# Attention and soft mixture of experts on 8 cores: loads issued in turn, new queue orders, and the last down product in plain 32-bit

**Profiler page.** How to read it: one execution, slowest core, us unless ns; L and a number is a source line. 1 busy time by engine, 2 the same in 40 slices (tenths; PEclk the granted TensorE clock), 3 DMA queues, 4 the chain that set the end, 5 groups by cost and what they waited for, 6 DMA issues and landing times.

```text
span 173.9 us, 3635 instructions; the slowest of 8 cores (171.1 to 173.9 us)
## 1 busy us (share of the span) xinstructions
PE 160.5 (92%) x1140; PEld 134.2 (77%) x1140; DVE 94.1 (54%) x210; ACT 89.4 (51%) x220; POOL 65.9 (38%) x75
## 2 busy tenths in 40 slices
PE   5199999999999997999999999999999999999952
PEld 4154785865998445458999999998999999999941
DVE  0027567658514769990645535575257545575442
ACT  3044546375545195787763365546454655546510
POOL 1058037993911100005532033455055533555320
PEclk9999999999999999999999999999999999999999
DMA  4999479600058990000028999989877997500001
GB/s 57 224 313 319 138 229 250 252 0 2 4 164 297 303 319 6 2 4 0 2 60 308 277 302 275 342 272 317 218 271 280 288 316 267 209 0 4 0 0 53
DMA packets 4305, 30.19 MB, mean 174 GB/s; under 512 B 496, under 2 KB 1120, under 8 KB 2112
## 3 DMA queue, kind: packets, MB, share of 16 engines
q1 hardware_dynamic: 4000, 29.45, 53.6%
q10 hardware_dynamic: 288, 0.52, 1.4%
HBM read 29.74 MB, written 0.23 MB: 172 GB/s over the span
## 4 chain that ended last, share of the span: by engine, by line
PE 85%; DVE 5%; DMA 4%; issue 3%; ACT 2%; DVEq 0%; ACTq 0%
PE banks L489 33%; PE banks L308 7%; PE banks L310 7%; PE banks L309 7%; PE banks L440 4%; DMA w_raw<-in_Wk 4%; PE banks L366 4%; PE banks L528 3%; PE banks L399 3%; PE banks L462 3%; PE banks L331 3%; PE banks L412 3%; PE banks L350 2%; PE banks L423 1%; PE banks L455 1%
## 5 line engine op out<-in xcount | busy, mean ns | idle before, releaser
L1181 POOL TENSOR_TENSOR down_halves<-weights_raw,down_halves 128x512 fp32r<-128x512 f32 x32 | 40.6, 1290 | 68.6 <-ACT down_halves L640 68.6
L489 PEld LDWEIGHTS banks<-slots,weights_raw 128*128 128x128 f32 x512 | 59.4, 192 | 1.6 <-issue 0.8
L489 PE MATMUL banks<-slots,weights_raw 128*128 128x128 f32 x512 | 59.8, 275 | 0.1
L1009 DVE SCALAR_TENSOR_TENSOR hidden<-banks,col_in,gate 128x128 f32<-128x128 f32 x64 | 18.0, 344 | 33.8 <-PE banks L489 29.9
L732 ACT ACTIVATE gate<-banks,col_in 128x128 f32<-128x128 f32 x64 | 18.2, 368 | 20.3 <-PE banks L489 20.3
L838 DVE TENSOR_TENSOR hidden_lo<-hidden,hidden_hi 128x512 fp32r<-128x512 f32 x16 | 21.9, 1367 | 2.3 <-ACT hidden_hi L640 1.2
L308 PE MATMUL banks<-down_halves,hidden_hi 128*128 128x256 f32 x64 | 19.4, 303 | 1.2 <-DVE hidden_lo L838 1.2
L640 ACT ACTIVATE hidden_hi<-hidden 128x512 fp32r<-128x512 f32 x16 | 10.1, 629 | 16.8 <-DVE hidden L1009 16.8
L310 PE MATMUL banks<-down_halves,hidden_lo 128*128 128x256 f32 x64 | 18.0, 282 | 0.0
L309 PE MATMUL banks<-down_halves,hidden_hi 128*128 128x256 f32 x64 | 18.0, 282 | 0.0
L640 ACT ACTIVATE down_halves<-weights_raw 128x1024 fp32r<-128x1024 f32 x16 | 17.1, 1067 | 0.0
(11 more groups left out here) (119 smaller groups left out, 225.2 us busy)
## 6 DMA issues: line engine op xcount, KB each, us to landing
weights_raw<-in_experts SPq DMA_DIRECT2D x16, 1536.0 KB, 8.9
se_in<-in_slot_embeds SPq DMA_DIRECT2D x1, 1024.0 KB, 13.9
w_raw<-in_Wk ACTq DMA_DIRECT2D x2, 256.0 KB, 7.4
Wq_s<-in_Wq SPq DMA_DIRECT2D x1, 512.0 KB, 8.9
w_raw<-in_Wv SPq DMA_DIRECT2D x1, 512.0 KB, 11.8
Wo_s<-in_Wo SPq DMA_DIRECT2D x1, 512.0 KB, 15.0
ctxT<-in_ctxT SPq DMA_DIRECT2D x2, 188.0 KB, 6.9
ctxT<-in_ctxT SPq DMA_DIRECT2D x1, 376.0 KB, 10.0
```

The lines of the kernel that those rows point to most:

```text
L489: mm = pe.matmul(dst[:, f * R:f * R + R], wraw[:, e % RING, first:first + P], expert_slots(c, e), start=c == 0, stop=c == DC - 1)
L1009: done = dve.scalar_tensor_tensor(out=hid[:, e % 2, f, :], in0=bank(GATE_UP_BANKS[UP])[:, f * R:f * R + R], scalar=bias_of(e, UP, f), in1= ...
L1181: done = pool.tensor_tensor(wd[:, e % DOWN_RING, 1, part], source, raw(wd[:, e % DOWN_RING, 0, part]), ALU.subtract)
```

**Timings so far.**

- time, median of 3 runs: 175.87 us (175.66 to 176.92)
- the profiled execution's own time: 175.46 us
- its span on the slowest core: 173.9 us
- TensorE (PE) busy: 160.5 us, 92%
- VectorE, ScalarE, GpSimd busy: 94.1, 89.4, 65.9 us
- chain that ended last: PE 85%, VectorE 5%, DMA 4%, issue 3%, ScalarE 2%
- DMA: 30.19 MB, mean 174 GB/s over the span

**Reference program.**

```python
def _L0_xattn_ref(x, context, Wq, Wk, Wv, Wo, bo):   # 8 heads of 64
    q = split_heads(x @ Wq)
    k = split_heads(context @ Wk)
    v = split_heads(context @ Wv)
    sim = jnp.einsum('bhid,bhjd->bhij', q, k) * scale
    attn = jax.nn.softmax(sim, axis=-1)
    out = jnp.einsum('bhij,bhjd->bhid', attn, v)
    return out.transpose(0, 2, 1, 3).reshape(...) @ Wo + bo

def _L0_ffn_ref(x, ...):                              # 16 experts, 64 slots each, F = 512
    x = _layernorm(x, norm_g, norm_b)
    se = _layernorm(slot_embeds, slot_g, slot_b) * scale
    logits = jnp.einsum('bnd,esd->bnes', x, se)
    dispatch = jax.nn.softmax(logits, axis=1)
    combine = jax.nn.softmax(logits.reshape(x.shape[0], x.shape[1], -1), axis=-1)
    slots = jnp.einsum('bnd,bnes->besd', x, dispatch)
    gate = jax.nn.gelu(jnp.einsum('besd,edf->besf', slots, Wg) + bg[None, :, None, :], approximate=False)
    up = jnp.einsum('besd,edf->besf', slots, Wu) + bu[None, :, None, :]
    eout = jnp.einsum('besf,efo->beso', gate * up, Wd) + bd[None, :, None, :]
    return jnp.einsum('bns,bso->bno', combine, eout.reshape(...))

x = x + _L0_xattn_ref(_layernorm(x, axis=-1), ctx_1024, Wq, Wk, Wv, Wo, bo)
x = x + _L0_ffn_ref(_layernorm(x, axis=-1), ...)
```

**Change tried.**

- Loads: ahead stand only one half of the context of item 0, x, and one half of Wk. The second half of the context waits until TensorE has done three of its warm-up transposes, the second half of Wk stands behind ScalarE's first activation, and each later load of the first stage is issued once an earlier one has landed.
- TensorE does 14 warm-up transposes instead of 10. The first keys take all four products of half 0, then all four of half 1 (four banks are used instead of three).
- The queues of all engines and the order of banks in `TURNS` are rewritten for attention and routing. Several moves and splits change their engine (`weight_lo(WK)` and `context_lo(0)` from GpSimd to VectorE, `context_lo(1)` the other way).
- v of item 1 and the keys share memory with buffers of later stages.
- The last expert's down product is four plain 32-bit matmuls on `hid` and the raw weights; its splits and their waits are left out.
- From expert 4 on, ScalarE makes the high half of the down weights of the next expert behind `output_first`, instead of that of the same expert ahead of `hidden_hi`. VectorE makes `hidden_lo` of an expert ahead of `output_second` of the one before it.

The diff, without most of the reordered lists:

```diff
@@ -105,22 +105,23 @@
     xT = at("xT", [P, DC, B * N], place(2) + 8064)
     probs = [at(f"probs{b}", [N, H, M], place(3 + b)) for b in range(B)]
     ww = [at(f"w{w}_halves", [P, 2, DC, INNER], down_at + 8192 * w, F32R) for w in range(2)]
-    v = [at("v0", [MK, MT, INNER], down_at + 16384), own("v1", [MK, MT, INNER])]
+    eo_at_byte, comb_at, cmb_at = room(B * 3 * D * 4), room(B * (ES + S) * 4), room(B * EP * N * 4)
+    v = [at("v0", [MK, MT, INNER], down_at + 16384), at("v1", [MK, MT, INNER], eo_at_byte)]
     pT = [at(f"pT{i}", [MK, MT, H // 2, N], slots_at + i * 5376) for i in range(3)]
     cT_hi = [at(f"ctxT{b}_hi", [P, DC, MP], hidden_at + b * 6016, F32R) for b in range(B)]
     cT_lo = [at(f"ctxT{b}_lo", [P, DC, MP], hidden_at + b * 6016 + 3008, F32R) for b in range(B)]
     qT = at("qT", [P, IC, B * N], hidden_at + 12032)
-    kT = [own(f"kT{b}", [P, IC, MP]) for b in range(B)]
+    kT = [at("kT0", [P, IC, MP], comb_at), at("kT1", [P, IC, MP], cmb_at)]
     aT = [own(f"aT{b}", [P, IC, N]) for b in range(B)]
 
-    comb = own("logits_combine", [N, B, ES + S])
-    cmb = own("combineT", [P, B, EP, N])
+    comb = at("logits_combine", [N, B, ES + S], comb_at)
+    cmb = at("combineT", [P, B, EP, N], cmb_at)
     seT = own("seT", [P, DC, ES])
     dispT = [own(f"dispT{b}", [P, ST, N]) for b in range(B)]
     disp_at = top[0]
     disp = own("dispatch", [N, B, ES])
     x_in = at("x_in", [N, B, D], disp_at + ES * 4)
-    eo = own("expert_out", [P, B, 3, D])
+    eo = at("expert_out", [P, B, 3, D], eo_at_byte)
     acc = own("acc", [N, B, D])
     x2 = own("x2", [N, B, D])
     x2T = own("x2T", [P, B, DC, N])
...
@@ -180,27 +181,27 @@
 
 
     TURNS = (
-        ("k", 0, 0, 4), ("k", 0, 1, 5), ("k", 0, 2, 6), ("k", 0, 3, 4), ("q", 0, 0, 6), ("q", 0, 1, 4),
-        ("k", 1, 2, 6), ("v", 1, 0, 4), ("k", 1, 0, 6), ("v", 0, 1, 4), ("v", 0, 0, 6), ("k", 1, 3, 4),
-        ("k", 1, 1, 6), ("p", 0, 1, 4), ("p", 0, 2, 6), ("p", 0, 0, 5), ("v", 1, 2, 6), ("v", 1, 1, 5),
...
@@ -261,15 +262,21 @@
 
     @block.sync
     def _(sp):
-        for c in range(DC):
-            sp.dma_start(cT[0][:, c, :], ctxT[0, :, c, :]).then_inc(s_ctx_in[c], 16)
-            if c == 0:
-                sp.dma_start(x_in[:], x).then_inc(s_x_in, 16)
+        sp.dma_start(cT[0][:, 0, :], ctxT[0, :, 0, :]).then_inc(s_ctx_in[0], 16)
+        sp.dma_start(x_in[:], x).then_inc(s_x_in, 16)
+
+        sp.wait_ge(s_warm, 1)
+        sp.dma_start(cT[0][:, 1, :], ctxT[0, :, 1, :]).then_inc(s_ctx_in[1], 16)
+        sp.wait_ge(s_ctx_in[0], 16)
         sp.dma_start(Wq_s[:], Wq).then_inc(s_q_in, 16)
+        sp.wait_ge(s_x_in, 16)
         sp.dma_start(cT[1][:], ctxT[1]).then_inc(s_ctx1_in, 16)
+        sp.wait_ge(s_ctx_in[1], 16)
         sp.dma_start(w_s[WV][:], Wv).then_inc(s_v_in, 16)
         sp.dma_start(col_in[:], cols_in).then_inc(s_cols_in, 16)
+        sp.wait_ge(s_q_in, 16)
         sp.dma_start(se_in[:], slot_embeds).then_inc(s_se_in, 16)
+        sp.wait_ge(s_ctx1_in, 16)
         sp.dma_start(Wo_s[:], Wo).then_inc(s_o_in, 16)
         sp.dma_start(row_in[:], rows).then_inc(s_rows_in, 16)
         sp.dma_start(bd_in[:], bd).then_inc(s_bd_in, 16)
@@ -301,13 +308,13 @@
 
     @block.tensor
     def _(pe):
-        def product(dst, terms):
+        def product(dst, terms, first=True, last=True):
 
             end = len(terms) - 1
             for i, (l_hi, l_lo, r_hi, r_lo) in enumerate(terms):
-                pe.matmul(dst, l_hi, r_hi, start=i == 0, stop=False)
+                pe.matmul(dst, l_hi, r_hi, start=first and i == 0, stop=False)
                 pe.matmul(dst, l_hi, r_lo, start=False, stop=False)
-                mm = pe.matmul(dst, l_lo, r_hi, start=False, stop=i == end)
+                mm = pe.matmul(dst, l_lo, r_hi, start=False, stop=last and i == end)
             return mm
 
         def take_turn(*product):
@@ -319,8 +326,10 @@
 
         def warm_up(times):
             pe.wait_ge(s_ident, 2)
-            for _ in range(times):
-                pe.transpose(bank(X_BANK)[:, 0:P], ident[:], ident[:])
+            for i in range(times):
+                mm = pe.transpose(bank(X_BANK)[:, 0:P], ident[:], ident[:])
+                if i == 2:
+                    mm.then_inc(s_warm, 1)
 
         def first_keys(c, i):
 
@@ -491,13 +500,24 @@
             mm.then_inc((s_gate_t, s_up_t)[w], 1)
 
         def down(e):
-            pe.wait_ge(s_wd_lo, e + 1)
-            pe.wait_ge(s_h_lo, e + 1)
+            if e < E - 1:
+                pe.wait_ge(s_wd_lo, e + 1)
+                pe.wait_ge(s_h_lo, e + 1)
+            else:
+                pe.wait_ge(s_hid, e + 1)
             if e < 2:
                 for t in [t[:3] for t in TURNS if t[3] == DOWN_BANKS[e]][-1:]:
                     pe.wait_ge(*moved(*t))
             for b in range(B):
                 need(pe, s_eo[b], e - 1)
+            if e == E - 1:
+
+                for f in range(FC):
+                    first = 2 * PIECE + f * D
+                    mm = pe.matmul(bank(DOWN_BANKS[e % 2])[:, 0:D], hid[:, e % 2, f, :],
+                                   wraw[:, e % RING, first:first + D], start=f == 0, stop=f == FC - 1)
+                mm.then_inc(s_dn_t, 1)
+                return
             product(bank(DOWN_BANKS[e % 2])[:, 0:D], [
                 (h_hi[:, e % 2, f, :], h_lo[:, e % 2, f, :])
                 + tuple(wd[:, e % DOWN_RING, i, f * D:f * D + D] for i in range(2)) for f in range(FC)]
...
@@ -528,60 +548,60 @@
             pe.matmul(bank(OUT_BANKS[b], N)[:, 0:D], cmb[:, b, k, :], eo[:, b, 2 if wrap else k % 2, :],
                       start=k == 0, stop=k == WRAP).then_inc(s_cb[b], 1)
 
-        warm_up(10)
+        warm_up(14)
         first_keys(0, 0)
         first_keys(0, 1)
         first_keys(0, 2)
+        first_keys(0, 3)
         first_keys(1, 0)
         first_keys(1, 1)
         first_keys(1, 2)
-        first_keys(0, 3)
+        first_keys(1, 3)
         transpose_x()
-        first_keys(1, 3)
         project_q(0)
         project_q(1)
+        project_k(0)
         scores(0, 0)
+        project_k(3)
+        scores(0, 1)
+        project_k(1)
+        project_v(1, 2)
+        scores(0, 2)
         project_k(2)
-        project_v(1, 0)
-        project_k(0)
-        scores(0, 1)
-        scores(0, 2)
+        project_v(0, 0)
         project_v(0, 1)
...
-        attend_values(1, 1)
-        transpose_embeddings(1)
-        transpose_embeddings(2)
-        transpose_x2(0)
         project_out(1, 1)
         route_logits(0, 0)
         route_logits(0, 1)
@@ -593,23 +613,23 @@
         transpose_logits(1, 0)
         transpose_dispatch(0, 0)
         transpose_combine(0, 1)
+        transpose_logits(1, 1)
         transpose_combine(0, 0)
         gather_slots(0, 0)
         gather_slots(0, 1)
         transpose_dispatch(0, 1)
-        transpose_logits(1, 1)
         transpose_dispatch(1, 0)
         gather_slots(0, 2)
         gather_slots(0, 3)
         gather_slots(1, 0)
         gather_slots(1, 1)
         transpose_dispatch(1, 1)
+        transpose_combine(1, 1)
         transpose_combine(1, 0)
-        transpose_combine(1, 1)
         project_hidden(0, GATE)
-        project_hidden(0, UP)
         gather_slots(1, 2)
         gather_slots(1, 3)
+        project_hidden(0, UP)
         project_hidden(1, GATE)
         project_hidden(1, UP)
         down(0)
...
@@ -754,81 +774,78 @@
             need(act, s_cb[0], e // 2 - 1)
             copy(eo_at(e, 0), bank(DOWN_BANKS[e % 2])[rows_of(e, 0), 0:D]).then_inc(s_eo[0], 1)
 
-        for c in range(DC):
-            act.dma_start(w_s[WK][:, c, :], Wk[:, c, :]).then_inc(s_k_in[c], 16)
+        act.dma_start(w_s[WK][:, 0, :], Wk[:, 0, :]).then_inc(s_k_in[0], 16)
         act.wait_ge(s_const, 1)
         act.activation(spare[:], minus_half[:, 0:1], ACT.Exp)
+        act.dma_start(w_s[WK][:, 1, :], Wk[:, 1, :]).then_inc(s_k_in[1], 16)
+        context_hi(0)
         weight_hi(WK)
-        context_hi(0)
-        move_keys(0, 1)
+        move_keys(0, 0)
         context_hi(1)
         move_x()
-        move_keys(0, 3)
         weight_hi(WV)
         move_queries(0)
         move_queries(1)
+        move_keys(1, 0)
...
         hidden_hi(0)
         hidden_gate(1)
         hidden_hi(1)
+        down_hi(3)
         output_first(0)
-        down_hi(3)
         hidden_gate(2)
         hidden_hi(2)
         output_first(1)
         hidden_gate(3)
         hidden_hi(3)
         output_first(2)
+        down_hi(4)
         for e in range(4, E):
             hidden_gate(e)
-            down_hi(e)
-            hidden_hi(e)
+            if e < E - 1:
+                hidden_hi(e)
             output_first(e - 1)
+            if e + 1 < E - 1:
+                down_hi(e + 1)
 
         output_first(E - 1)
 
...
@@ -1021,49 +1038,54 @@
             dve.tensor_copy(eo_at(e, 1), bank(DOWN_BANKS[e % 2])[rows_of(e, 1), 0:D]).then_inc(s_eo[1], 1)
 
         statistics_x()
-        move_keys(0, 0)
```

(164 more changed lines are left out.)

**Predicted.** The prediction took TensorE to bound the kernel almost throughout, with gains only where it stands still: 175.87 - 2.0 (start) - 0.2 (middle) - 1.0 (end) = 172.7 us, range 170.9 to 174.7.

**Effect.** Slower: a run takes 10.8% more time than it did.

The changed kernel takes 195.56 us (median of 4 runs, 194.96 to 195.86), the kernel before 176.39 us beside it (4 runs, 175.66 to 177.41): ratio 1.108, 95% interval 1.097 to 1.120. The profiled execution took 195.27 us. In all four executions some cores ran at a granted clock (the share of the full rate at which TensorE may run) near 0.84 on average and the others near 1.00; which cores these were changed from one execution to the next.

The account below looks back on a forecast made before the run.

Parts of the forecast that it names:

- The step that failed: Expert loop, 82 to 160 us: TensorE busy for all 78.00 us at full granted clock, so time comes only from its idle places.
- The start: First key product: needing only half of Wk and of the context, it begins near 6.1 us instead of 8.14; 2.0 us gained.
- The middle: Wait on the routing softmax, TensorE idle 1.06 us of the 8 us from 62 us: new orders gain 0.2 us.
- The end: Last down product: without waiting for low hidden values it starts near 166.1 us instead of 167.41; end 1.0 us sooner.
- The loop: Expert loop: halving the down weights an expert ahead on ScalarE buys nothing, as TensorE waits for no one.

**Why the prediction was wrong.**

The prediction was 172.7 us: 2.0 us gained at the start, 0.2 in the middle, 1.0 at the end, from 175.87. Measured were 195.56 us. The step that failed stands at its beginning. It took the full granted clock of TensorE in the expert loop (78.00 us of busy time at 1.00 in the kernel before) as given after the change too, and concluded that time can only come from three places where TensorE stands still. The clock is a fourth place, and it was put at nothing: no term of the sum, and no rival, spoke of the four more warm-up transposes. The runs showed 0.81 in its place on two to six cores, worth 22.3 us.

**The main cause.** Four more warm-up transposes at the start, 14 instead of 10, bring TensorE's granted clock down to 0.81 on two to six of the eight cores, from about 12 us to 171 to 173 us. On such a core an expert takes 6.40 us instead of 5.43, and the core ends at 190 to 194 us. With 10 transposes in place of 14 and the whole rest of the change left in, the kernel took 173.25 us (ratio to before 0.983, 0.977 to 0.990): 22.3 us less. The old kernel with 20 transposes and nothing else changed took 196.98 us; with 14, two executions of ten took 197 us, so that in the old kernel 14 are seldom enough. All 48 executions with 10 transposes, of four kernels, stayed at or below 177.53 us. On one chip the low clock came in 6 of 16 executions with 14 transposes and in none of 33 with 10; on a second chip in 5 of 5 with 20 and in none of 11 with 10. So the low clock goes with the warm-up, not with the chip or the hour.

**How the warm-up gets there.** After 10 transposes (2.37 us of work) the first key products begin at 0.63 us a record on every core. That is the pace of the lower of TensorE's two levels (1.2 GHz): on core 7 of the changed kernel the same records are 0.63 us apart where the granted clock in the profile's rows reads 0.50. After 14 unbroken ones (3.22 us) some cores run them at 0.33 us, the upper level (2.4 GHz), from the first one on. In the profiled executions with 14 or 20 transposes (four kernels) at least one core had gone over to the upper level before 7 us; in those with 10 (four kernels) none did before 8 us. Ten transposes of which seven came late, so that the keys followed 0.35 us behind, left the pace at 0.63 us and the kernel at 173.13 us. So it is the length of the warm-up, not its nearness to the keys; whether the total or the absence of a pause counts was not separated.

Early upper cores aren't enough by themselves: the old kernel with 14 had some in an execution that took 175.89 us without any core at 0.81. But the cores fall in pairs (0 and 1, 2 and 3, and so on), and in every fall that a trace holds, both cores of the pair had been early by the recorded changes of their clocks. In the four profiled executions with 14 or 20 transposes both cores of nine pairs reached the upper level before 7.1 us, and five of these pairs fell; of the other seven pairs none did. So in the changed kernel core 4, early at 5.1 us, stayed at 1.00 beside core 5, which was late (13.2 us), while cores 0 and 1 (5.8 and 5.6 us) and cores 6 and 7 (5.1 and 4.8 us) fell. That the early upper level is the trigger and not merely something that comes along with it is inferred; no run separated them. Why four of the nine early pairs did not fall is open, and so is what in the new orders makes the fall more frequent.

**Pairs, not a die.** The Trainium skill, "TensorE: Matmul & The Clock Gate", Part 1 (The HAM clock gate), describes a peak-current limiter that takes a whole die to 13/16 of the clock once a third core on it runs dense matmuls, within about 5 to 20 us, and holds it while the load lasts. The level agrees with these traces (0.81). The condition doesn't: the old kernel ran dense matmuls on all eight cores for 78 us at 1.00, and in the changed kernel pairs of cores fell (0 and 1, 6 and 7), not a die. Nor does the hold, taken die by die: in the changed kernel with all loads issued at once the four cores of one die got 1.00 back near 172.5 us and kept TensorE busy at it for 14 of the 15 us from 173 to 188 us. What had ended by then was the work of the other die (168.3 to 171.4 us). In every profiled fall the clock came back at 170.7 to 173.1 us, when the undisturbed cores were done or nearly so; that their end is what brings it back is inferred, as the time from fall to return (158.5 to 161.2 us) hardly varied.

**Without the four transposes** the kernel took 173.25 us, a gain of 2.7 us on the 175.99 beside it where 3.2 were forecast. That the total is near is in part luck: the three parts, read from one profiled execution of each kernel, came out at 0.6, 0.8 and 1.1 us instead of 2.0, 0.2 and 1.0.

**The start, 2.0 us forecast: mis-sized.** The forecast took the slowest core of one execution, whose first key product began at 8.14 us; the eight cores began at 5.63 to 8.14 us, median 6.60. With the new loads and 10 transposes they begin at 5.11 to 7.38 us, median 6.00: 0.6 us. The old kernel with the new loads alone took 175.35 us against 175.99 (ratio 0.996, 0.992 to 1.001). A price read from one core was what its own loads happened to cost. The forecast also took the four products of half 0 for four records, 2.2 to 2.5 us; a product is two records, so they are eight and take longer, which leaves the second halves more time to land.

**The middle, 0.2 us forecast: right in sign, too small.** With 10 transposes the last expert's gate product begins at 157.52 us (median of the cores), before at 158.88: 1.4 us earlier, of which 0.6 is the start. Some 0.8 us is left for attention and routing together.

**The end, 1.0 us forecast: right, with two small errors that cancel.** From the start of the last gate product to the last result, the slowest core needed 11.66 us before (159.83 to 171.49) and 10.56 us with the new end (159.29 to 169.85): 1.1 us. The wait for the low half of the hidden values is gone. The forecast put the combine ahead at 0.43 us and the twelve old matmuls at 1.4; they took 0.66 us (measured with the new end) and 1.67 us (167.41 to 169.08). The four plain matmuls take 1.74 us.

**The loop, no gain forecast from halving an expert ahead: right.** Where the clock stays up, an expert takes 5.43 us before and after.

**What to carry to other kernels.**

Count a warm-up as work with a price of its own: change its length alone, in several executions on all cores, before anything else is added to it, and look at the spans and the clock of every core first. When a kernel on eight cores gets slower by some 11% with the same stalls, the clock of its cores is the first row to read, not the queues. A few executions don't clear a longer warm-up: the old kernel with 14 transposes showed the low clock in only two of ten. A start time that differs from core to core is to be taken as the median of the cores, not from the slowest.

**What the runs showed of the hardware that was not expected.**

- A TensorE at 0.81 for some 160 us, which came with 0.85 us more of transposes in the first 5.2 us of the program and not without them. With 20 transposes it came in 5 of 5 executions, with 14 in 2 of 10 (kernel before), 4 of 6 (changed, old loads) and 4 of 4 (changed), with 10 in none of 48.
- The fall took cores in pairs in each of the 15 executions that had one: 0 and 1 with 6 and 7, or 4 and 5 alone, or three pairs, or all eight once (with 20 transposes, 197.80 us). The number of fallen cores hardly changed the time: in the changed kernel 194.96 us with two and 195.86 us with six.
- The clock came back at 170.7 to 173.1 us although the fallen cores went on at full load, in one execution all four of a die.
- The granted clock in the rows doesn't show everything: at the start of the program, ahead of the first change of clock that the trace holds, it read 1.00 for first keys at 0.63 us a record, and later 1.00 for others at 0.33.
